# Another order for the fill of a fused cross-attention kernel

### What does this kernel compute?

```python
def _cma(x1, x2, ...):
    x1n = _ln(x1, ln1_g, ln1_b)
    x2n = _ln(x2, ln2_g, ln2_b)
    q = x1n @ Wq + bq
    k = x2n @ Wk + bk
    v = x2n @ Wv + bv
    attn = softmax(einsum('bqe,bke->bqk', q, k) * e ** -0.5, axis=-1)
    ctx = einsum('bqk,bke->bqe', attn, v)
    return ctx @ Wo + bo
output = _cma(text, audio, ...) + _cma(text, video, ...) + text
residual = output
output = _ln(output, ln_g, ln_b) @ fc_W + fc_b
return output + residual
```

### Which lines change?

- Loads: Wk, x of pair 0, Wv, then the contexts of pair 0; Wo and the rows of biases after that.
- x of pair 0 has its own statistics signal and its own chain of scalars, ahead of the chain of pair 0's contexts.
- The chains leave out the multiplication by the root of the count. The normalised values are smaller by that root, and m, o and f are scaled up by it when their high and low parts are made. The last pair's chain keeps a multiplication, by 1 / root.
- cn of pair 0 is made on ScalarE; pair 0's attention stands on GpSimd ahead of the normalised context of pair 2.
- o's first half stands ahead of the periods, its second half behind u of pair 0; both bias rows are added by one matmul. The dense layer's bias row is added on VectorE to one row of the scaled weights.
- Scores of pair 0 come first in period 0; the transposition of cn of pairs 0 and 1, the making of k2T, m_lo, v2T, o_hi, o_lo, f_hi and f_lo, and ScalarE's steps in periods -1 to 2 are moved.

```diff
+            def load_wkv_x():
+                sp.dma_start(wkv[:, :, 0, :], w_kv[:, 0].rearrange("a p e -> p a e")).then_inc(wkv_in[0], 16)
+                sp.dma_start(x_ring[:, 0], x_pairs[0]).then_inc(x_first_in, 16)
+                sp.dma_start(wkv[:, :, 1, :], w_kv[:, 1].rearrange("a p e -> p a e")).then_inc(wkv_in[1], 16)
...
-            run_periods(period, 4, 6, before={-5: load_wkv, -4: load_wo, -3: load_wf})
+            load_wkv_x()
+            run_periods(period, 4, 6, before={-5: load_wo, -3: load_wf})
...
                 pool.tensor_tensor(var_eps[:, w, cols], squares, add, ALU.add).then_inc(var_done, 1)
-                pool.wait_ge(var_done, k + 1)
-                pool.tensor_tensor(power[:, w, cols], var_eps[:, w, cols], minus_half[:, cols], ALU.pow).then_inc(power_done, 1)
-                pool.wait_ge(power_done, k + 1)
-                pool.tensor_tensor(rstd[:, r, cols], power[:, w, cols], root, ALU.mult).then_inc(rstd_done, 1)
-                pool.wait_ge(rstd_done, k + 1)
+                pool.wait_ge(var_done, n)
...
+                    pool.tensor_tensor(rstd[:, r, cols], var_eps[:, w, cols], minus_half[:, cols], ALU.pow).then_inc(rstd_done, 1)
+                pool.wait_ge(rstd_done, n)
...
             def period(t):
-                if t == 0:
-                    normalise_attn(t)
+                if t == -3:
+                    norm_scalars(0, 0, 2)
+                    norm_scalars(0, 2, 6)
+                    return
                 norm_scalars(t + 3, 0 if is_pair(t + 3) else 6, 8 if is_pair(t - 2) else 6)
+                if t == -1:
+                    normalise_attn(0)
                 if t == 1:
-                    normalise_attn(t)
+                    normalise_attn(1)
                 if is_pair(t + 3):
                     normalise_c(t + 3)
...
+            def normalise_first_c():
+                act.wait_ge(norm_ready, chains(0))
+                for a in range(2):
+                    for b in range(2):
+                        i = 2 + 2 * a + b
+                        last = act.activation(cn[:, 0, a, b, :], raw[:, 0, a, b, :], ACT.Identity,
+                                              bias=offset[:, 0, i:i + 1], scale=rstd[:, 0, i:i + 1])
+                last.then_inc(cn_ready, 1)
...
+                if t == -1:
+                    make_m_hi()
+                    xn_high(t, v)
+                    normalise_first_c()
+                    take_uT(t, v)
+                    take_cT(t, v)
+                    normalise_x(t)
+                    make_o_hi()
+                    return
+                if t == 0:
+                    xn_high(t, v)
+                    exponentials(t, w)
+                    take_cT(t, v)
+                    normalise_x(t)
+                    take_uT(t, v)
+                    return
...
+            make_q2T()
+            make_v2T()
+            run_periods(period, 3, 2)
...
-            run_periods(period, 4, 4, before={-3: make_k2T, 0: scale_f, 1: fold_f})
+            run_periods(period, 4, 4, before={-4: make_k2T, -2: make_m_lo, 2: fold_f})
...
-                pe.matmul(o, mean_dc[0:1, :], rows[0:1, BO[a], :], start=False, stop=True).then_inc(o_made, 1)
...
+            def add_o_biases():
+                pe.wait_ge(consts_made, 1)
+                pe.wait_ge(rows_in, 16)
+                pe.matmul(bank_o[:, 0:DT], mean_dc[0:2, :], o_rows[:, :], start=False, stop=True).then_inc(o_made, 1)
...
             def period(t):
                 w, v = t % 2, (t + 1) % 2
+                if t == 0:
+                    scores(t)
...
+                if t == -1:
+                    turn_c(0)
+                    make_o(1).then_inc(o_made, 1)
...
+            make_o(0)
+            run_periods(period, 3, 1, before={1: make_f_means})
```

More of the change, by code:

```diff
@@ L52, in xattn_kernel @@
     SCALE = float(E) ** -0.5
+    O_SCALE, F_SCALE = float(P) ** 0.5, float(DT) ** 0.5
+    M_SCALE = SCALE * O_SCALE * F_SCALE
     NORMS, BIASES = 8, 12
@@ L84, in xattn_kernel @@
         counts_eps = sb("counts_eps", [P, 8])
-        counts_root = sb("counts_root", [P, 8])
-        one = sb("one", [P, 8])
+        unit = sb("unit", [P, 8])
         cols = sb("cols", [P, 2 * NORMS + BIASES])
@@ L89, in xattn_kernel @@
         bias_cols = cols[:, 2 * NORMS:2 * NORMS + BIASES]
-        rows = sb("rows", [1, 3, E])
+        o_rows = sb("o_rows", [2, DT])
+        f_row = sb("f_row", [1, DT])
         wq = sb("wq", [P, 2, KT, E])
@@ L127, in xattn_kernel @@
         var_eps = sb("var_eps", [P, 2, 8])
-        power = sb("power", [P, 2, 8])
+        power = sb("power", [P, 2])
         mean_rstd = sb("mean_rstd", [P, 2, 8])
@@ L167, in xattn_kernel @@
         hi_made, lo_made = sem("hi_made"), sem("lo_made")
+        x_first_in, x_first_bn_done = sem("x_first_in"), sem("x_first_bn_done")
         loaded = [sem(f"loaded{s}") for s in range(X_RING)]
@@ L210, in y_chain, with chains, loads @@
             return p + 5
+        def chains(k):
+            return k + 2
+        def loads(p):
+            return 48 * (p // X_RING + 1) - (16 if p % X_RING == 0 else 0)
         def mixes(p):
@@ L258, in load @@
                 arrived = loaded[p % X_RING]
-                sp.dma_start(x_ring[:, p % X_RING], x_pairs[p]).then_inc(arrived, 16)
+                if p > 0:
+                    sp.dma_start(x_ring[:, p % X_RING], x_pairs[p]).then_inc(arrived, 16)
                 sp.dma_start(raw[:, p % RING, 0], c_pairs[p]).then_inc(arrived, 16)
@@ L296, in period @@
                     store(t - 4)
-            def load_wkv():
-                for i in range(2):
-                    sp.dma_start(wkv[:, :, i, :], w_kv[:, i].rearrange("a p e -> p a e")).then_inc(wkv_in[i], 16)
+            def load_wkv_x():
+                sp.dma_start(wkv[:, :, 0, :], w_kv[:, 0].rearrange("a p e -> p a e")).then_inc(wkv_in[0], 16)
+                sp.dma_start(x_ring[:, 0], x_pairs[0]).then_inc(x_first_in, 16)
+                sp.dma_start(wkv[:, :, 1, :], w_kv[:, 1].rearrange("a p e -> p a e")).then_inc(wkv_in[1], 16)
             def load_wo():
-                sp.dma_start(rows[:, :, :], bias_rows).then_inc(rows_in, 16)
                 sp.dma_start(wo[:, :, :, :], w_o.rearrange("a (k p) d -> p a k d", p=P)).then_inc(wo_in, 16)
+                sp.dma_start(o_rows[:, :], bias_rows[0, 0:2, :]).then_inc(rows_in, 16)
             def load_wf():
+                sp.dma_start(f_row[:, :], bias_rows[0, 2:3, :]).then_inc(wf_in, 16)
                 sp.dma_start(wf[:, :, :], fc_w.rearrange("(k p) d -> p k d", p=P)).then_inc(wf_in, 16)
-            run_periods(period, 4, 6, before={-5: load_wkv, -4: load_wo, -3: load_wf})
+            load_wkv_x()
+            run_periods(period, 4, 6, before={-5: load_wo, -3: load_wf})
             for s in range(2):
@@ L318, in _ @@
                 pool.memset(counts_eps[:, rows], EPS * n)
-                pool.memset(counts_root[:, rows], float(n) ** 0.5)
-            pool.memset(one[:, :], 1.0)
+                pool.memset(unit[:, rows], float(n) ** -0.5)
             pool.memset(minus_half[:, :], -0.5).then_inc(half_made, 1)
@@ L330, in norm_scalars @@
                 wait_pairs(pool, yn_ready, k - 8)
-                if first < 6:
+                n = chains(k) if after > 2 else 1
+                if after == 2:
+                    pool.wait_ge(x_first_bn_done, 1)
+                elif first < 6:
                     pool.wait_ge(in_bn_done, k + 1)
@@ L341, in norm_scalars @@
                 pool.tensor_tensor(var_eps[:, w, cols], squares, add, ALU.add).then_inc(var_done, 1)
-                pool.wait_ge(var_done, k + 1)
-                pool.tensor_tensor(power[:, w, cols], var_eps[:, w, cols], minus_half[:, cols], ALU.pow).then_inc(power_done, 1)
-                pool.wait_ge(power_done, k + 1)
-                pool.tensor_tensor(rstd[:, r, cols], power[:, w, cols], root, ALU.mult).then_inc(rstd_done, 1)
-                pool.wait_ge(rstd_done, k + 1)
+                pool.wait_ge(var_done, n)
+                if k == y_chain(PAIRS - 1):
+                    pool.tensor_tensor(power[:, :], var_eps[:, w, cols], minus_half[:, cols], ALU.pow).then_inc(power_done, 1)
+                    pool.wait_ge(power_done, 1)
+                    pool.tensor_tensor(rstd[:, r, cols], power[:, :], unit[:, cols], ALU.mult).then_inc(rstd_done, 1)
+                else:
+                    pool.tensor_tensor(rstd[:, r, cols], var_eps[:, w, cols], minus_half[:, cols], ALU.pow).then_inc(rstd_done, 1)
+                pool.wait_ge(rstd_done, n)
                 pool.tensor_tensor(mean_rstd[:, w, cols], mean, rstd[:, r, cols], ALU.mult).then_inc(prod_done, 1)
-                pool.wait_ge(prod_done, k + 1)
-                pool.tensor_tensor(offset[:, r, cols], one[:, cols], mean_rstd[:, w, cols], ALU.subtract).then_inc(norm_ready, 1)
+                pool.wait_ge(prod_done, n)
```

(104 more changed lines are left out.)

11 lines of the change are left out of this document (5 added, 6 removed).

### What does the profiler show before the change?

One profiled execution on the slowest core, in us unless ns is written; L12 is line 12 of the kernel. 1 busy time (PEld: TensorE's weight loads), 2 busy tenths in 40 slices (PEclk: granted clock), 3 DMA queues, 4 the chain that ended last, 5 costly groups with the idle time before them and its releaser, 6 DMA issues.

```text
span 260.7 us, 6739 instructions
## 1 busy us (share of the span) xinstructions
PE 250.8 (96%) x2134; PEld 245.0 (94%) x2134; DVE 218.3 (84%) x415; ACT 201.2 (77%) x566; POOL 174.2 (67%) x359
## 2 busy tenths in 40 slices
PE   7699879999999999999999999999999999999995
PEld 7577879999999999999999999999999999999884
DVE  3576987888888999888888899988888889776784
ACT  3576788888888888988888888898888888887741
POOL 1598997677667767767766776777876776633240
PEclk9999999999999999999999999999999999999999
DMA  6975464566655566566655565556665543332104
GB/s 176 325 197 175 113 171 118 147 202 205 189 176 173 170 173 176 167 197 202 203 178 180 164 186 167 181 166 201 205 201 177 170 151 113 121 116 90 44 1 160
DMA packets 58501, 43.19 MB, mean 166 GB/s; under 512 B 4705, under 2 KB 54625, under 8 KB 58466
## 3 DMA queue, kind: packets, MB, share of 16 engines
q1 hardware_dynamic: 58466, 42.77, 54.5%
HBM read 26.49 MB, written 16.25 MB: 164 GB/s over the span
## 4 chain that ended last, share of the span: by engine, by line
PE 83%; POOL 7%; DVE 4%; DMA 2%; issue 1%; ACT 1%; SPq 1%; DVEq 0%; POOLq 0%
PE bank_s L898 10%; PE bank_ac L938 10%; PE bank_u L953 5%; PE bank_y L973 5%; PE bank_y L968 5%; PE bank_y L969 5%; PE bank_u L954 5%; PE bank_u L958 5%; PE bank_pT L829 5%; PE bank_xT L912 5%; PE bank_f L880 5%; PE bank_f L868 5%; PE bank_f L867 5%; PE bank_ac L850 5%; POOL cn L358 3%; POOL power L343 2%
## 5 line engine op out<-in xcount | busy, mean ns | idle before, releaser
L358 POOL TENSOR_SCALAR cn<-raw,rstd,offset 128x128 f32<-128x128 f32 x128 | 56.4, 459 | 3.2
L343 POOL TENSOR_TENSOR power<-var_eps,minus_half 128x8 f32<-128x8 f32 (+2 forms) x37 | 54.3, 1468 | 2.9
L366 POOL TENSOR_TENSOR attn<-exps,inv_sum 128x512 f32<-128x512 f32 x31 | 32.3, 1043 | 35.5 <-DVE inv_sum L620 35.5
L466 ACT ACTIVATE exps<-bank_s,neg_max 128x128 f32<-128x128 f32 x128 | 45.1, 373 | 1.0 <-DVE neg_max L604 1.0
L431 ACT ACTIVATE yT_hi<-bank_ac 128x512 fp32r<-128x512 f32 x28 | 16.7, 597 | 31.1 <-PE bank_ac L850 31.1
L453 ACT ACTIVATE xn<-x_ring,offset,rstd 128x256 f32<-128x256 f32 x64 | 35.1, 606 | 3.2 <-POOL offset L349 3.2
L480 ACT ACTIVATE yn<-y,offset,rstd 128x256 f32<-128x256 f32 x63 | 35.1, 622 | 2.3 <-POOL offset L349 2.3
L953 PE MATMUL bank_u<-xT_hi,m_hi 128*128 128x256 f32 x128 | 35.9, 303 | 0.0
L938 PE MATMUL bank_ac<-attnT,cn 128*128 128x128 f32 x256 | 34.0, 276 | 0.4 <-ACT attnT L441 0.4
L954 PE MATMUL bank_u<-xT_hi,m_lo 128*128 128x256 f32 x128 | 33.2, 281 | 0.0
L731 DVE TENSOR_TENSOR xT_lo<-bank_xT,xT_hi 128x512 fp32r<-128x512 f32 x32 | 22.1, 691 | 12.7 <-ACT xT_hi L436 12.6
(11 more groups left out here) (154 smaller groups left out, 705.2 us busy)
## 6 DMA issues: line engine op xcount, KB each, us to landing
x_ring<-in_x SPq DMA_DIRECT2D x32, 256.0 KB, 2.8
out<-result SPq DMA_DIRECT2D x31, 256.0 KB, 3.3
scratch<-turned SPq DMA_DIRECT2D x30, 256.0 KB, 2.1
mixed<-scratch SPq DMA_DIRECT2D x120, 64.0 KB, 2.8
raw<-in_ctx SPq DMA_DIRECT2D x32, 128.0 KB, 2.8
raw<-in_fside SPq DMA_DIRECT2D x32, 128.0 KB, 3.2
wq<-in_Wq SPq DMA_DIRECT2D x2, 256.0 KB, 3.1
wkv<-in_Wkv SPq DMA_DIRECT2D x2, 256.0 KB, 5.1
```

Source lines behind the costliest of these rows:

```text
L343: pool.tensor_tensor(power[:, w, cols], var_eps[:, w, cols], minus_half[:, cols], ALU.pow).then_inc(power_done, 1)
L358: last = pool.tensor_scalar(cn[:, p % CN_RING, a, b, :], raw[:, r, a, b, :], rstd[:, r, i:i + 1], offset[:, r, i:i + 1], ALU.mult, ALU.add)
L466: last = act.activation(exps[:, w, i, :], bank_s[:, i * P:(i + 1) * P], ACT.Exp, bias=neg_max[:, w, i:i + 1], accum_out=exp_sum[:, w, i:i ...
```

### How long did it take before?

| | |
|---|---|
| median of 3 runs | 262.42 us (262.21 to 262.6) |
| the profiled execution | 262.48 us, its span 260.7 us |
| TensorE busy | 250.8 us, 96% of the span |
| VectorE busy | 218.3 us, 84% |
| ScalarE busy | 201.2 us, 77% |
| GpSimd busy | 174.2 us, 67% |
| granted TensorE clock | 1.0 in every stretch |
| chain that ended last | TensorE 83%, GpSimd 7%, VectorE 4%, DMA 2% |

### Did it help?

Change in run time: +2.9%.

The kernel became slower: 269.86 us as the median of 6 runs (269.18 to 270.89) against 262.34 us (261.79 to 262.6) for the kernel before, a ratio of 1.029 with a 95% interval of 1.0268 to 1.0313.

The account below looks back on a forecast made before the run. Once filled, TensorE was taken as the bound, so only an earlier start of its unbroken run counts: 0.75 us gained by pair 2's attention, perhaps 0.2 us more in the tail. Predicted 261.5 us, range 260.4 to 262.5.

Parts of the forecast that it names:

- From there GpSimd is nearly always busy to pair 2's attention: In the fill, after pair 0's attention: GpSimd has almost no idle time until pair 2's attention, whose end starts TensorE's unbroken run.
- The sum for that point: At pair 2's attention: 1.2 us earlier, plus 0.8 for three chains, plus some 0.5 of idle, less 1.75: 0.75 us gained.
- Its attention about 1.2 us earlier than 22.04 us: Early fill: pair 0's attention on GpSimd comes about 1.2 us earlier than its 22.04 us in the kernel before.
- and not 1.5: Early fill: u and the scores of pair 0 were estimated to come about 1.5 us earlier.
- The 1.75 us of context behind the attention: GpSimd in the fill: pair 2's normalised context, formerly done ahead, now stands behind pair 0's attention, taking 1.75 us off the gain.
- The unbroken run as a constant: Long middle: TensorE is busy for all of 186.40 us, so the change counts only by how much earlier that run begins.
- The strongest way to slower: Pair 2's scores: late context delays VectorE's transpose and the memory trip, TensorE waits, 263.2 us; slower by over 0.2% had 0.12.
- the 0.27 us a chain: Scalar chains: dropping a multiplication brings the next start 0.27 us earlier in every chain but the last; three chains give 0.8 us.
- The 0.2 us that were forecast from shorter chains in the tail: End of the kernel: the tail's shorter chains may give 0.2 us more.

### Why was the prediction wrong?

**The main cause.** The prediction forecast a gain, to 261.5 us, and the kernel took 269.86 us. The largest part is one wait that the new order made. The low part of f stood in VectorE's queue ahead of acT_lo, the low part of the product of pair 1's attention and context, which TensorE needs next. The low part of f needs the high part, which the change had put on ScalarE behind pair 2's exponentials. VectorE stood still for 2.81 us and TensorE for 2.65 us behind it. With the low part moved to the end of VectorE's period and nothing else changed, the kernel took 266.59 us, 3.3 of the 7.5 us.

**The step that failed: "From there GpSimd is nearly always busy to pair 2's attention".** The prediction took the end of pair 2's attention on GpSimd for the start of TensorE's unbroken run. The sum for that point counted GpSimd's operations alone, as if nothing else could hold pair 2's attention. In the kernel before that was so: GpSimd ended that attention without a pause ahead of it. After the change GpSimd stood idle for 1.87 us before it, for sums that VectorE inverted late. That attention started at 41.48 us where the sum gave 37.0; of these 4.5 us the idle time is 1.9 us, and the late attention of pair 0, told below, is 2.3 us. The lines of the diff that move the high and low parts were in view and were not priced; each takes only about 0.7 us, and what they cost was the place in a queue. Pair 2's attention was transposed, and the unbroken run could begin, at 42.57 us, where the sum gave about 38.1.

**"Its attention about 1.2 us earlier than 22.04 us".** This is pair 0's attention, the first term of the sum. It came at 23.14 us, 1.1 us later. Pair 0's u did start earlier, at 14.75 instead of 15.71 us, and its scores at 17.74 instead of 18.37 us: 1.0 and 0.6 us, and not 1.5. Its own chain of scalars gave nothing here. The statistics of pair 0's x had been put behind the making of the prepared Wk in VectorE's queue, where VectorE waited 4.18 us for TensorE, and x was normalised from 12.17 us on instead of 11.73; u came earlier because m's low part did (13.78 instead of 14.97 us). In the five traces of kernels with this order (the kernel after, and four with a part of the change put back) VectorE waits there, 3.0 to 4.2 us, and x is normalised from 11.11 to 12.17 us on. Then VectorE did the scaling of f (0.60 us and a row of 0.41 us) and the statistics before it inverted pair 0's sums. It is the same fault at two more places: an engine that releases the next one was left out of the sum.

**The 1.75 us of context behind the attention.** The sum held that 1.75 us of normalised context, moved behind pair 0's attention on GpSimd, would delay what follows. This term held in direction and size. With pair 0's attention put back behind that context, alone, the kernel took 268.35 us, 1.5 us less, and in its trace pair 1's attention follows pair 0's by 7.07 us and not by 8.83, 1.76 us less.

**The unbroken run as a constant.** The prediction took the long middle, in which TensorE is never idle, to last as long as before. It grew by 0.093 us a period, 2.3 us in 25 periods. Tiles left out or made smaller at the start of the program moved o and f, which TensorE streams in every period, from 32 past a multiple of 64 bytes to a multiple of 64. In the kernel before, that displacement alone made 264.57 us out of 262.22 us; in the kernel after, undoing it made 268.10 us and brought the period from 7.353 to 7.267 us. No row of the kernel before could have told of it, but that the diff moved the tiles could be read from the declarations.

**The strongest way to slower.** The prediction named a wait of TensorE for the mixed blocks of pair 2, the transposed contexts that come back from memory, at 263.2 us. They were not waited for: pair 2's scores followed pair 1's transposed attention directly, at 33.56 us. The kernel became slower, but by other ways.

**What held.** TensorE's middle is full in both kernels, so a shift of its start goes into the end, less what the periods themselves lose. Without the multiplication a chain of six columns takes 2.27 us from its first operation to the context behind it, where it took 2.55 us, so the 0.27 us a chain were right. With f's low part later, pair 0's attention behind the context and o and f at their old place, all three, the kernel took 262.32 us, level with the 262.27 us of the kernel before. In that kernel's profiled execution the run began at 37.92 us, 0.9 us earlier than before (0.75 us had been forecast for that point), and 0.73 us of it were left at pair 28; in the medians of the times no gain is seen. The 0.2 us that were forecast from shorter chains in the tail did not come: from pair 28's transposed attention it was 33.05 us to the end of the span before and 33.2 us after.

### What carries over to other kernels?

When an operation with a wait is moved within an in-order queue, price what stands behind it and not its own duration: write down for each new place when its input is there, and which engine's next result is queued behind. A fill that ends at one engine should be summed through every engine that releases it. And when a change alters the declarations of tiles, compare the start addresses of the matmul operands of the steady loop in the two compiled programs before a difference in the loop is put down to the order of the work.

### What did the runs show of the hardware?

**The place of a streamed tile changes a matmul's time.** With o and f (256 columns, 4 bytes each) at 32 past a multiple of 64 bytes, a dense matmul's median was 276 ns; at a multiple of 64 it was 280 to 281 ns, with the same instructions, in both directions. In the traces six dense matmuls in a row take 0.68 us from the first start to the next group's in the kernel before (153.25 to 153.93 us) and 0.71 us after (152.04 to 152.75 us): 113 and 118 ns each. Two unused tiles of 32 bytes switched it. Only this one displacement was tried; other places were not tried, and tiles of weights were not moved by themselves. Two readings in the same traces fit. The matmuls of u stream xT, which by the declarations starts at a multiple of 64 bytes in both kernels: their medians are 280 to 284 ns before and 281 ns after. And their weights, m, moved in the same way as o and f, without a gain or loss that shows in these medians.

The page "TensorE: Matmul & The Clock Gate" of the Trainium skill, section "Wait — 56ns, not 53.3ns?", gives back-to-back matmuls at the full clock as the columns over 2.4 GHz and about 2.5 ns. That would be an estimate of 109 ns for 256 columns; the traces have 113 and 118 ns, so here the measurement decides. The page "SBUF — State Buffer" of the Trainium skill, section "Operand start alignment", lets a float32 operand start at any multiple of its 4 bytes; both starts are legal in these runs, and their speeds differ.

**The clock fell behind a wait, but not behind every one.** In the traced execution of the kernel after, TensorE waited from 37.4 to 40.1 us and once more before 42.57. The granted clock was still 1.00 from 40 to 41 us, 0.56 in the mean from 41 to 44, and 1.00 again from 45 us on, with TensorE busy without a pause since 42.57. Four transpositions took 1.11 us where they had taken 0.66 us in the kernel before. With pair 0's attention put back behind the context, TensorE waited 2.69 us at the same place, to 39.62 us, and the clock stayed at 1.00 there; in that execution it had fallen earlier, to 0.65 from 16 to 19 us. Of the six runs of the kernel after, the two whose mean clock was 1.0 took 269.18 and 269.63 us, and the others, at 0.987 to 0.994, took 269.76 to 270.89 us, with medians 0.6 us apart. By that difference the clock is worth about 0.6 us of the 7.5 us, and it is not the main cause. The Trainium skill's page "TensorE: Matmul & The Clock Gate", in the section "What's actually happening" of its part 1, has it that activity releases a throttle which is the default; the trace agrees, in that the clock came back while TensorE was busy without a pause.
